# First layer of a two-layer megakernel: another order of transfers and of the work on four engines

**Profile.** How to read it: one execution, slowest core, us unless ns; L and a number is a source line. 1 busy time by engine, 2 the same in 40 slices (tenths; PEclk the granted TensorE clock), 3 DMA queues, 4 the chain that set the end, 5 groups by cost and what they waited for, 6 DMA issues and landing times.

```text
span 371.5 us, 5472 instructions; the slowest of 8 cores (366.8 to 371.5 us)
## 1 busy us (share of the span) xinstructions
PE 320.3 (86%) x1975; PEld 197.4 (53%) x1975; DVE 261.8 (70%) x405; ACT 187.0 (50%) x328; POOL 146.6 (39%) x145
## 2 busy tenths in 40 slices
PE   0598897996969989939987899998899999988866
PEld 0145664654645878828966677776433323322226
DVE  2576799899699992597685777777888898830022
ACT  1448964342243221344664243433677777677770
POOL 4011959766253642242655789975101010010000
PEclk9999998996989999967998999999999999999998
DMA  6999100000003920052559991000000000000001
GB/s 109 158 245 228 34 1 2 0 3 0 2 0 94 302 82 0 0 162 63 169 134 148 153 159 34 0 2 0 3 0 3 3 0 3 0 2 2 0 0 58
DMA packets 21573, 21.88 MB, mean 59 GB/s; under 512 B 3482, under 2 KB 18346, under 8 KB 21546
## 3 DMA queue, kind: packets, MB, share of 16 engines
q1 hardware_dynamic: 20810, 20.37, 25.1%
q0 software_dynamic: 736, 1.16, 2.7%
HBM read 19.75 MB, written 3.78 MB: 63 GB/s over the span
## 4 chain that ended last, share of the span: by engine, by line
PE 43%; DVE 8%; ACT 2%; issue 2%; DMA 1%; ACTq 0%
PE ps L1545 8%; PE ps L1527 7%; PE ps L1535 5%; PE ps L54 3%; PE ps L55 3%; PE ps L56 3%; PE ps L1457 2%; PE ps L1502 2%; PE ps L1506 2%; PE ps L1504 2%; ACT parts L1721 2%; DMA q_stack<-m_rows 1%; DVE half_max L1832 1%; DVE parts L1946 1%; PE ps L1554 1%
## 5 line engine op out<-in xcount | busy, mean ns | idle before, releaser
L1721 ACT ACTIVATE parts<-ps 128x512 f32<-128x512 f32 x128 | 65.8, 602 | 23.3 <-PE ps L1527 23.3
L1922 DVE TENSOR_REDUCE half_max<-ps 128x1 f32<-128x512 f32 x90 | 56.0, 682 | 8.3 <-PE ps L1535 8.1
L1527 PE MATMUL ps<-q_stack,k_stack 99*128 99x512 bf16 x128 | 45.3, 382 | 4.6 <-ACT parts L1721 3.2
L838 DVE TENSOR_SCALAR mask<-region,entry 128x2048 bf16<-128x2048 bf16 (+1 forms) x36 | 34.1, 967 | 3.0 <-PE ps L463 2.9
L463 PE MATMUL ps<-mask,table 128*32 128x512 bf16 (+1 forms) x432 | 31.5, 421 | 5.0 <-DVE mask L838 4.9
L1832 DVE TENSOR_REDUCE half_max<-ps 128x1 f32<-128x512 f32 x38 | 26.1, 687 | 12.1 <-PE ps L1457 12.1
L1545 PE MATMUL ps<-parts,v_sb 128*32 128x512 f32 x256 | 34.1, 605 | 0.1
L1535 PE MATMUL ps<-k_stack,q_stack 96*128 96x512 bf16 x90 | 33.7, 380 | 0.4 <-DVE half_max L1922 0.4
L1527 PEld LDWEIGHTS ps<-q_stack,k_stack 99*128 99x128 bf16 x128 | 11.7, 97 | 39.3 <-ACT parts L1721 24.7
L54 PE MATMUL ps<-xt_hi,gu_hi 128*128 128x512 f32 (+2 forms) x56 | 28.1, 502 | 1.3 <-DVE qkv L1853 1.3
L887 DVE RECIPROCAL stage<-stage 128x512 f32<-128x512 f32 x8 | 26.7, 3343 | 0.0
(11 more groups left out here) (246 smaller groups left out, 818.6 us busy)
## 6 DMA issues: line engine op xcount, KB each, us to landing
k_stack<-k_parts SPq DMA_DIRECT2D x24, 128.0 KB, 6.0
k_parts<-parts SPq DMA_DIRECT2D x4, 384.0 KB, 2.6
q_stack<-q_parts SPq DMA_DIRECT2D x24, 64.0 KB, 6.7
region<-in_gate_w SPq DMA_DIRECT2D x2, 704.0 KB, 8.5
region<-in_up_w SPq DMA_DIRECT2D x2, 704.0 KB, 6.9
dn<-in_down_w SPq DMA_DIRECT2D x1, 1408.0 KB, 8.1
region<-idx_rows SPq DMA_DIRECT2D x4, 312.0 KB, 10.8
x_sb<-in_x SPq DMA_DIRECT2D x2, 512.0 KB, 10.8
```

The source lines that it names most:

```text
L838: dve.tensor_scalar(mask[:, n % MASKS, :, 0:cols], idx[:, :, lo:lo + cols], entry[:, g:g + 1], None, ALU.is_equal).then_inc(mask_ok, 1)
L1527: pe.matmul(ps[:, n % 3, :], k_stack[hg][0:ROWS + PART, j, s * P:(s + 1) * P], q_stack[hg][0:ROWS + PART, j, :], start=True, stop=True).th ...
L1721: act.activation(probs[:, s % 2, j, :], ps[:, (HG * t + j) % 3, :], ACT.Exp, scale=1.0 / HD ** 0.5).then_inc(exp_ok, 1)
L1922: dve.tensor_reduce(half_max[:, g % 2, u:u + 1], ps[:, max_bank(g, u), :], AX.X, ALU.max, negate=True).then_inc(reduced, 1)
```

**Old kernel.**

| | before |
|---|---|
| median of 3 runs | 372.88 us (372.8 to 401.6) |
| profiled execution, its own time | 373.21 us |
| its span on the slowest core | 371.5 us (cores: 366.8 to 371.5) |
| PE busy | 320.3 us, 86% |
| DVE busy | 261.8 us, 70% |
| ACT busy | 187.0 us, 50% |
| POOL busy | 146.6 us, 39% |
| DMA | 21.88 MB, mean 59 GB/s |

**Reference program.**

```python
xn = _layernorm(x)
# first layer, attention (the weights Wqa and Wka have biases bqa and bka)
h = (xn - mu) * rsqrt(var + 1e-5) * ln_g + ln_b
query, keys, values = h @ Wq.T + bq, h @ Wk.T + bk, h @ Wv.T + bv
qw = exp((query @ Wqa.T + bqa) / sqrt(256))
qw = qw / cumsum(qw, axis=1)
pooled_query = cumsum(qw * query, axis=1)
mixed = pooled_query * keys
kw = exp((mixed @ Wka.T + bka) / sqrt(256))
kw = kw / cumsum(kw, axis=1)
attn = cumsum(kw * mixed, axis=1) * values
# first layer, feed-forward: 256 -> 688 -> 256, each weight is lut[idx]
gate, up = xn @ lut[gate_idx].T, xn @ lut[up_idx].T
ffn = (silu(gate) * up) @ lut[down_idx].T
x = x + attn + ffn
# the second layer follows: 16-head softmax attention beside 8 routed experts, top 2, and a shared one
```

**Modification.**

- The first rows of indices come in two transfers of 512 columns, not one of 1,024. The second half is issued when the first half and the first tokens have landed, and the four index pieces when all tokens have landed.
- Wq and Wqa are loaded right behind the tokens, the small vectors next, and the other weights between the index pieces. Each of Wq and Wqa has a semaphore of its own; the vectors share one.
- PE, DVE, ACT and POOL get new lists of steps with the same steps in them. Look-ups of slices 3 to 8 stand earlier on PE and DVE, gate and up products and down chunks stand between the two halves of the attention work, and reciprocals, sums and pooled sums of the attention stand in another order on DVE.

The diff, cut to its core (the lists of PE and DVE are cut in the middle, those of ACT and POOL after their start):

```diff
      x1_ok, rows_ok, routing_ready) = (sem(f"l0_{n}") for n in names)
-    w_in = [sem("l0_w_in"), sem("l0_w_in_later")]
...
+    VECTORS = 7
+    W_GROUP = {WQ: (0, 1), WQA: (1, 1), WK: (2, 3), WKA: (2, 3), WV: (2, 3)}
+
+    def weights_of(w):
+
+        group, loads = W_GROUP[w]
+        return w_in[group], loads * 16
+
...
         def load_weight(w, name):
-            sp.dma_start(w_raw[:, w, :, :], a["W" + name].rearrange("(k p) o -> p k o", p=P)).then_inc(w_in[w != WQ], 16)
+            sp.dma_start(w_raw[:, w, :, :], a["W" + name].rearrange("(k p) o -> p k o", p=P)).then_inc(weights_of(w)[0], 16)
...
 
         sp.dma_start(lut[:], a["lut"]).then_inc(small_in, 16)
         sp.dma_start(entry[:], a["entry"]).then_inc(small_in, 16)
         rows = a["x"].rearrange("(n p) d -> p n d", p=P)
         sp.dma_start(x_sb[:, 0:TT, :], rows[:, 0:TT, :]).then_inc(x_first_in, 16)
         sp.dma_start(x_sb[:, TT:NT, :], rows[:, TT:NT, :]).then_inc(x_second_in, 16)
-        sp.dma_start(ln_g[:], a["ln_g"]).then_inc(g_in, 16)
-        sp.dma_start(ln_b[:], a["ln_b"]).then_inc(g_in, 16)
         load_weight(WQ, "q")
+        load_weight(WQA, "qa")
+        sp.dma_start(ln_g[:], a["ln_g"]).then_inc(vectors_in, 16)
+        sp.dma_start(ln_b[:], a["ln_b"]).then_inc(vectors_in, 16)
         for w, name in ((WQ, "q"), (WQA, "qa"), (WK, "k"), (WKA, "ka"), (WV, "v")):
             load_bias(w, name)
-        load_weight(WQA, "qa")
+        copy_indices(0)
         load_weight(WK, "k")
-        copy_indices(0)
-        load_weight(WV, "v")
         load_weight(WKA, "ka")
         copy_indices(1)
+        load_weight(WV, "v")
         copy_indices(2)
         copy_indices(3)
         sp.dma_start(order[:], a["order"]).then_inc(order_in, 16)
...
     @block.gpsimd
     def _(pool):
-        def cast_first():
+        def cast_first(i):
+            cols = slice(i * 512, (i + 1) * 512)
             for h in range(2):
-                pool.dma_start(first_rows[h * HALF_P:(h + 1) * HALF_P, :], a["idx"][0:HALF_P, h, 0:REPEATED * 512]
+                pool.dma_start(first_rows[h * HALF_P:(h + 1) * HALF_P, cols], a["idx"][0:HALF_P, h, cols]
                                ).then_inc(rows_in, 16)
 
         def cast_indices(i):
...
-        cast_first()
+        cast_first(0)
         pool.memset(ident[:], 0.0).then_inc(ident_zero, 1)
         pool.wait_ge(ident_zero, 1)
         pool.affine_select(out=ident[:], in_=ident[:], compare_op=ALU.not_equal, fill=1.0, base=0,
                            pattern=[[-1, P]], channel_multiplier=1).then_inc(ident_ok, 1)
+        pool.wait_ge(x_first_in, 16)
+        pool.wait_ge(rows_in, 2 * 16)
+        cast_first(1)
+        pool.wait_ge(x_second_in, 16)
         for i in range(len(PIECES)):
             cast_indices(i)
         weight_low(WQ)
         weight_low(WQA)
         weight_low(WK)
         weight_low(WKA)
+        weight_low(WV)
         split_low(0, 0, 0)
-        weight_low(WV)
         split_low(0, 0, 1)
         routing_fills(pool, routing, routing_ready)
         pool.wait_ge(routing_ready, 6)
+        routing_rows(pool, routing, routing_ready, 0)
+        pool.wait_ge(routing_ready, 8)
         hidden_low(0)
...
 
 
+            pe.wait_ge(rows_in, (i + 1) * 2 * 16)
             for b in range(4):
                 if i and b >= 2:
...
         def bias_of_norm(w):
 
-            pe.wait_ge(w_in[w != WQ], 16 if w == WQ else 4 * 16)
-            pe.wait_ge(g_in, 2 * 16)
...
                     ins.then_inc(add_ps, 1)
 
         pe.wait_ge(repeat_ok, 1)
-        pe.wait_ge(rows_in, 32)
         repeat_rows(0)
         repeat_rows(1)
         pe.wait_ge(table_ok, 1)
-        look_up(0, range(0, 4))
+        look_up(0, range(0, 2))
         bias_of_norm(WQ)
-        look_up(1, range(0, 4))
+        look_up(0, range(2, 4))
+        look_up(1, range(0, 3))
         turn(0, 0)
+        look_up(1, range(3, 4))
         turn(0, 1)
         look_up(2, range(0, 3))
         turn(0, 2)
         look_up(2, range(3, 4))
+        look_up(3, range(0, 2))
         bias_of_norm(WK)
         first_queries(0, 0)
         bias_of_norm(WV)
+        look_up(3, range(2, 3))
         first_queries(0, 1)
+        look_up(3, range(3, 4))
         turn(0, 3)
+        look_up(4, range(0, 1))
         turn(1, 0)
-        look_up(3, range(0, 1))
+        look_up(4, range(1, 3))
+        gate_and_up(0)
+        look_up(4, range(3, 4))
         turn(1, 1)
-        gate_and_up(0)
-        look_up(3, range(1, 2))
+        look_up(5, range(0, 1))
         second_queries(0, 0)
-        look_up(3, range(2, 3))
+        gate_and_up(1)
+        look_up(5, range(1, 2))
+        turn(1, 2)
         second_queries(0, 1)
-        gate_and_up(1)
+        turn(1, 3)
         first_queries(1, 0)
-        turn(1, 2)
-        look_up(3, range(3, 4))
-        turn(1, 3)
-        look_up(4, range(0, 1))
+        look_up(5, range(2, 3))
         first_queries(1, 1)
-        look_up(4, range(1, 2))
+        look_up(5, range(3, 4))
         gate_and_up(2)
-        look_up(4, range(2, 3))
+        look_up(6, range(0, 1))
         down_chunk(0)
+        look_up(6, range(1, 2))
+        down_chunk(1)
+        gate_and_up(3)
+        look_up(6, range(2, 3))
+        down_chunk(2)
+        look_up(6, range(3, 4))
         second_queries(1, 0)
...
         second_keys(0, 1)
-        look_up(6, range(3, 4))
+        down_chunk(4)
         first_keys(1, 0)
-        look_up(7, range(0, 1))
+        gate_and_up(6)
         first_keys(1, 1)
-        look_up(7, range(1, 4))
-        gate_and_up(4)
-        look_up(8, range(0, 1))
+        down_chunk(5)
+        gate_and_up(7)
         second_keys(1, 0)
-        look_up(8, range(1, 2))
+        gate_and_up(8)
         second_keys(1, 1)
-        look_up(8, range(2, 3))
+        down_chunk(6)
         late_values(0, 0)
-        look_up(8, range(3, 4))
+        gate_and_up(9)
         late_values(0, 1)
-        gate_and_up(5)
-        down_chunk(4)
-        gate_and_up(6)
+        gate_and_up(10)
+        down_chunk(7)
         add_attention(0)
-        gate_and_up(7)
-        down_chunk(5)
-        gate_and_up(8)
-        down_chunk(6)
+        down_chunk(8)
+        gate_and_up(11)
+        down_chunk(9)
         late_values(1, 0)
-        down_chunk(7)
-        gate_and_up(9)
-        down_chunk(8)
-        gate_and_up(10)
-        down_chunk(9)
-        gate_and_up(11)
+        down_chunk(10)
         late_values(1, 1)
-        down_chunk(10)
+        down_chunk(11)
         add_attention(1)
-        down_chunk(11)
...
@@ -741,80 +755,80 @@
         copy_repeated(0, 0)
         copy_repeated(0, 1)
         copy_repeated(1, 0)
+        weight_high(WQ)
         copy_repeated(1, 1)
         copy_repeated(1, 2)
-        copy_repeated(1, 3)
         act.wait_ge(*stats_kept)
         act.wait_ge(constants, 1)
         act.activation(small[:, 0, :], var[:], ACT.Sqrt, bias=eps_col[:]).then_inc(root, 1)
-        weight_high(WQ)
+        copy_repeated(1, 3)
+        weight_high(WQA)
...
-        copy_repeated(0, 2)
         dve.wait_ge(x_first_in, 16)
         statistics(0, x_rows)
+        copy_repeated(0, 2)
         copy_repeated(0, 3)
-        masks(0, range(0, 1))
+        masks(0, range(0, 2))
         dve.wait_ge(x_second_in, 16)
         statistics(1, x_rows)
-        masks(0, range(1, 2))
+        masks(0, range(2, 3))
         dve.wait_ge(x_rows, NT)
         stats_of(dve)
-        masks(0, range(2, 4))
-        masks(1, range(0, 1))
+        masks(0, range(3, 4))
+        dve.wait_ge(vectors_in, VECTORS * 16)
+        for w in (WQA, WKA):
+            dve.tensor_scalar(bias[:, w, :], b_raw[:, w, :], SCALE0, None, ALU.mult).then_inc(bias_ok, 1)
+        bias_sum(WQ)
         dve.wait_ge(root, 1)
         dve.reciprocal(rstd[:], small[:, 0, :]).then_inc(stat_step, 1)
-        masks(1, range(1, 2))
         dve.wait_ge(stat_step, 1)
         dve.tensor_tensor(small[:, 3, :], rstd[:], rstd[:], ALU.mult).then_inc(stat_step, 1)
-        keep_low(0)
+        masks(1, range(0, 1))
         dve.wait_ge(stat_step, 2)
         dve.tensor_tensor(small[:, 1, :], var[:], small[:, 3, :], ALU.mult).then_inc(stat_step, 1)
         dve.scalar_tensor_tensor(shift[:], mean[:], -1.0, rstd[:], ALU.mult, ALU.mult).then_inc(stat_step, 1)
-        masks(1, range(2, 3))
+        keep_low(0)
         dve.wait_ge(root, 2)
         dve.reciprocal(small[:, 0, :], small[:, 2, :]).then_inc(stat_step, 1)
         dve.wait_ge(stat_step, 5)
         dve.tensor_tensor(rstd_h[:], rstd[:], small[:, 0, :], ALU.mult).then_inc(stat_step, 1)
         dve.tensor_tensor(shift_h[:], shift[:], small[:, 0, :], ALU.mult).then_inc(stat_step, 1)
-        masks(1, range(3, 4))
-        dve.wait_ge(b_in, 5 * 16)
-        for w in (WQA, WKA):
-            dve.tensor_scalar(bias[:, w, :], b_raw[:, w, :], SCALE0, None, ALU.mult).then_inc(bias_ok, 1)
-        bias_sum(WQ)
+        masks(1, range(1, 4))
+        masks(2, range(0, 4))
+        turned_low(0, 0)
```

(229 more changed lines are left out.)

2 lines of the change are left out of this document (1 added, 1 removed).

**Estimate beforehand.** PE was taken as busiest in the first layer, DVE close behind, with time lost mainly where PE stands still in its written order. 2 + 5 + 1 - 2 = 6 us off; forecast 366.5 us, range 359 to 375 us.

**Outcome.** The kernel now needs 1.3% less time.

| | before | after |
|---|---|---|
| median | 373.74 us (4 runs, 372.80 to 401.60) | 367.73 us (4 runs, 367.36 to 369.06) |
| ratio | | 0.987, 95% interval 0.984 to 0.991 |
| profiled execution, its own time | 373.21 us | 367.36 us |
| its span on the slowest core | 371.5 us | 365.6 us |
| PE busy | 320.3 us | 316.5 us |

The kernel became about 5 us faster: the four runs of before are 372.80, 372.88, 374.59 and 401.60 us, and the last is of a slower state that any kernel meets in some of its runs and that the ratios leave out. The three others have a median of 372.88 us, 5.2 us above 367.73.

A forecast was written before the change was run, and what follows sets the result against it.

The forecast's parts named there:

- The waits late in the layer: First layer, PE: masks and look-ups stand earlier, so most of 9.1 us of later waits go, part returns; 5 us net.
- the clock: First layer, PE: a steadier PE may win back about 1 us of granted clock.
- The start: First layer's start: smaller first rows and earlier tokens start the look-ups a little sooner; 2 us of the 12 there.
- The index pieces: Index pieces are issued later, while the transfers are saturated at 230 GB/s; 2 us against the gain.
- The way it could have ended slower: Index pieces arrive so late that the fourth slice's look-ups stall PE about 10 us, later waits stay: 381 us.

**Why the prediction was right, and where its terms were not.**

The prediction was 366.5 us with a range of 359 to 375 us; the measured median was 367.73 us. (Its own sum, 6 us off 372.88 us, gives 366.9 us.) The direction and both mechanisms were right, but that the total came out so close is luck: the gain was put at about half and the loss at a third of what they are, an earlier start was counted that did not come, and the errors cancelled.

**Main cause.** The new order of work on the four engines makes the kernel faster. With the transfers put back to their old form, the kernel took 361.65 us against 373.24 us before, 11.6 us less (ratio 0.970, interval 0.965 to 0.974). From 40 us to the end of the first layer PE (TensorE's matmuls) stood idle for 13.4 us before and for 3.7 us with the new order. The new transfers, put alone into the kernel before, made it 6.3 us slower (379.58 us), and they take about that much of the gain back: the whole change came to 367.55 us beside these runs.

- **The waits late in the layer.** The prediction counted 5 us for the low parts that DVE keeps late and 1 us for the clock, 6 us in all. That is the term mis-sized: the new order alone is worth 11.6 us. The prediction took PE's named waits for such low parts, 4.7 and 4.4 us, as the whole of what could be won, and took part of it off again because DVE is full. Taken singly, they are worth even less: with only three of those steps moved ahead of a 3.3 us reciprocal, the kernel before got 1.5 us faster (371.73 us), since PE then waited 8.0 us for masks, not 4.9. From 40 us to the end of the layer, the new order with the old transfers took 107.65 us and not 119.02 us: 9.7 us less idle time of PE and 1.7 us less busy time, as the clock rose from 0.94 to 1.00. DVE was busy for 101 of these 108 us, against 99 of 119 us before. The likely reason is that look-ups, projections and down products are now spread over the layer, so that neither engine runs dry; no run took the lists apart further than the three steps.
- **The start.** The prediction counted 2 us for an earlier start of the look-ups. The first look-up began at 16.23 us, 15.06 us before, for PE waited 9.0 us for the first half of the rows and 3.6 us more for the second, which is issued only when the first half and the first tokens have landed. A wait of 2.2 us for a mask behind it went, and on core 2, the slowest in both profiles, the look-ups of the first slice ended at 20.9 and not at 22.9 us; but on core 4 they ended later, at about 22.7 and not at 20.3 us. On core 2 too the lead did not last: the first query matmul, the first of the attention's products, started at 43.30 us, 35.68 us before. The start of the look-ups did not decide it. With the index pieces issued at once and the rows still in halves, PE waited for the second half until 23 us, and the layer on core 2 still ended at 151.24 us, 2.7 us ahead of the same core of the changed kernel. What decided it is in the next point.
- **The index pieces.** The prediction took off 2 us for pieces that are issued later; this term too was undersized, as the transfers cost 5.9 us in the whole change (367.55 against 361.65 us). The mechanism was right. The pieces go out at 11.33 and not at 3.52 us; DVE waits 5.3 us for one of them, and PE stands until 37.86 us. The prediction missed two follow-up costs. The first is Wv, a weight that is now loaded behind two of the pieces: ACT waits for it until 38.28 us, 10.3 us long, on this core, and on all sixteen cores of two profiled executions the first query matmul starts 5.0 us after that wait ends. On the slowest core it starts at 43.30 us, and at 40.98 us with the transfers put back: 2.3 us. The second is the clock: after the thin stretch from 30 to 40 us (4.26 us of work in 10) PE's granted clock is 0.50, which is the lower of its two levels, 1.2 against 2.4 GHz, just as the attention's matmuls begin, and one of 128x512 takes 0.63 and not 0.39 us. From the first query matmul to the layer's end the new order takes 106.7 us at full clock and 110.6 us on that core of the changed kernel: 3.9 us, all of them busy time. Together they put the end of the layer at 153.90 and not at 147.65 us, close to the 5.9 us measured. With the pieces issued at once and the first rows whole, the kernel took 362.55 us. How much of the whole cost is the hold on the pieces and how much the split of the rows was not settled: with the split kept and the pieces issued at once, two executions gave 363.3 us and two 366.1 and 366.6 us. The clock's part does follow the hold: in that kernel's profile seven of eight cores kept the full clock behind the first query matmul, in the changed kernel none of sixteen, and the eighth is the one on which ACT still waited for Wv.
- **The way it could have ended slower.** The prediction gave 381 us for the case in which the fourth slice's look-ups stall for about 10 us and the later waits stay. The stall came, at 5.2 us, but the later waits went. Nearest to that case is the kernel with the new transfers and the old lists, in which the later waits stay (5.8 and 4.4 us for low parts); it took 379.58 us.

The Trainium skill, on the page "TensorE: Matmul & The Clock Gate", in the section "Part 1: The HAM clock gate", says that the clock gate has two states, half and full, that half is the state of an idle PE, and that activity releases it. The trace of the changed kernel agrees: 0.50 after the stretch in which PE was busy for 4.26 of 10 us, and matmuls of 0.63 us under it and of 0.39 us at 1.00.

The page "DMA: Bandwidth & Descriptors" of the Trainium skill, in its section "Anatomy of one DMA — SWDGE (gpsimd) path", says that the transfer engines wait for no semaphore, and that the wait lies with the sequencer that issues the transfer. The trace agrees: POOL's list stands until the second tokens have landed, and the transfers are issued at 11.33 us, behind that wait.

**What to carry to other kernels.**

When engines run in a written order and two of them are near full, price a reordering by all the idle time and low clock of the bounding engine over the stage (13.4 us here), and not by the few named waits; and don't expect one moved step to bring it, as the wait moves to the next late thing (1.5 us for three moved steps). Test the order of transfers and the order of work apart: here one was worth 11.6 us and the other cost 6 us, and the sum hid both. A hold that lets one transfer pass has to be read where the held data, and those queued behind them, are used: there it delayed the attention's first matmul by 2.3 us and starved PE right ahead of its dense work, and the clock made the other 3.9 us of the loss.

**What the runs showed of the hardware.**

What a low clock costs depends on what falls under it. In the changed kernel 0.50 to 0.79 from 40 us, under dense matmuls, cost 1.4 to 4.7 us of busy time. With the index pieces issued at once and the first rows whole, the clock was 0.50 from 20 to 30 us and 0.77 from 30 to 40 us on the slowest core, and the part behind the first query matmul took 106.68 us, as long as with full clock. That does not make the early stretch free: the four cores of that run with 0.77 to 0.80 from 30 us started their queries at 41.3 to 41.9 us, the four with 1.00 at 38.8 to 40.9 us.

A short wait can bring the clock down, and need not. With the pieces at once and the rows in halves, core 0 showed 1.00 until it had waited 1.40 us, and 0.50 from 45 us on. Core 2 waited 1.62 us for a mask, and the 24 look-up matmuls behind it, from 35.09 us, took 1.49 us, which is the full level; at the lower one 24 took 2.75 us (from 25.38 us).

The granted clock that the profile shows is not to be trusted ahead of its first change. In the kernel before, it is 1.00 from the start and from 20 us on, yet the look-ups' matmuls from 20 to 25 us, grouped by shape (busy us, mean ns, idle before), are those of the lower level:

```profile
...
L463 PE MATMUL ps<-mask,table 128*32 128x512 bf16 x32 | 3.9, 627 | 0.0
...
```

From 30 to 35 us, with the clock shown as 1.00 just the same, they take 380 ns:

```profile
...
L463 PE MATMUL ps<-mask,table 128*32 128x512 bf16 x48 | 3.0, 380 | 1.2 <-DVE mask L838 1.2
...
```

The changed kernel reached 381 ns earlier, in the stretch from 20 us, and lost it again at 37.86 us, where its matmuls took 628 ns. At the start of a trace the durations of like matmuls tell the level, not the clock column.
